# First layer: scores as row-group products of 32 rows for each head, no spread q, PSUM dealt anew, unrolled with the order of work laid out anew

## What was changed

The spread q and its four copies on ScalarE go. The scores of a chunk are four products, one for each head, with 32 rows (partitions 32 hd to 32 hd + 31 of kt and qt) and 128 columns, each head into a PSUM bank of its own: scores lie in columns 0 to 255 of banks 4 to 7, the output in columns 256 to 511 of banks 4 and 5, the transposed output and the projection in 256 to 511 of 6 and 7. VectorE masks all eight in one instruction. The loop is gone: every engine runs all rounds written out, with an order of stages of its own, and a unit's stages are spread over more rounds (TensorE works on h of unit n, q, k and scores of n - 2, output of n - 3 and projection of n - 5 in round n). SyncE issues all sixteen loads of x at once and then the later layers' weights. The sums themselves stay the same.

```diff
@@ tiles and PSUM
-        v, gc, qx = each("v", [P, CH, 256]), each("gc", [P, CH, 256]), each("qx", [P, CH, 4, P])
-        ktok, S, am = each("ktok", [P, P]), each("S", [P, 256]), each("am", [P, CH, 4, P])
...
+        am, = each("am", [P, 4, CH, P])
...
-        a_ps = lambda c: ps[:, 4 + c, :]
-        o_ps = ps[:, 6, :]
-        oT_ps, out_ps = ps[:, 7, :], ps[:, 7, 0:256]
+        a_ps = ps[:, 4:8, 0:256]
+        o_ps, o_all = lambda c: ps[:, 4 + c, 256:512], ps[:, 4:6, 256:512]
+        oT_ps, out_ps = ps[:, 6:8, 256:512], ps[:, 6, 256:512]
+        causal8 = C["causal"].unsqueeze(1).unsqueeze(1).to_broadcast([P, 4, CH, P])
...
-        def q_of_head(j, hd):
-            rows = slice(32 * hd, 32 * hd + 32)
-            return qx[j][rows, :, hd, :], qt[j][rows, :].rearrange("p (c t) -> p c t", c=CH)
@@ SyncE
+            for u in range(UNITS):
+                sp.dma_start(x[:, u * CH:u * CH + CH, :], x_dram[u:u + 1].rearrange("s (c p) d -> p (s c) d", p=P)
+                             ).then_inc(s_x[u], 16)
            load_later_weights(sp)
...
@@ TensorE, before: order of a body (scores)
-                    pe.wait_ge(s_qx, b + 1)
-                    nc.tensor.matmul(a_ps(0), kt[bj][:, 0:P], qx[bj][:, 0, :, :], start=True, stop=True).then_inc(s_a, 1)
...
-                    nc.tensor.matmul(a_ps(1), kt[bj][:, P:256], qx[bj][:, 1, :, :], start=True, stop=True).then_inc(s_a, 1)
@@ TensorE, after: one round, whole
+            for n in range(UNITS + 5):
+                if 0 <= n - 2 < UNITS:
+                    u = n - 2
+                    if u > 0:
+                        pe.wait_ge(s_S, u)
+                    nc.tensor.matmul(q_ps, wqk[:, 0:P], hT[u % 2][:, :], start=True, stop=True)
+                    nc.tensor.matmul(k_ps, wqk[:, P:256], hT[u % 2][:, :], start=True, stop=True).then_inc(s_qk, 1)
+                if n < UNITS:
+                    u = n
+                    pe.wait_ge(s_h, u + 1)
+                    if u > 0:
+                        pe.wait_ge(s_zm, u)
+                    for ch in range(CH):
+                        last = nc.tensor.transpose(hT_ps[:, P * ch:P * ch + P], h[u % 2][:, ch, :], C["ident"])
+                    last.then_inc(s_hTt, 1)
+                if 0 <= n - 5 < UNITS:
+                    u = n - 5
+                    pe.wait_ge(s_on, u + 1)
+                    if u > 0:
+                        pe.wait_ge(s_x1, u)
+                    pe.wait_ge(s_am, min(u + 3, UNITS))
+                    for ch in range(CH):
+                        for half in range(2):
+                            last = nc.tensor.transpose(oT_ps[:, ch, P * half:P * half + P], on[u % 2][:, ch, P * half:P * half + P], C["ident"])
+                    last.then_inc(s_oTt, 1)
+                if 0 <= n - 3 < UNITS:
+                    u = n - 3
+                    pe.wait_ge(s_am, u + 1)
+                    for ch in range(CH):
+                        for hd in range(4):
+                            nc.tensor.matmul(o_ps(ch)[:, 64 * hd:64 * hd + 64], am[u % 2][:, hd, ch, :], v[u % 2][:, ch, 64 * hd:64 * hd + 64],
+                                             start=(hd == 0), stop=False, skip_group_check=True)
+                    nc.tensor.matmul(o_ps(1), qt[u % 2][:, P:256], S[u % 2][:, :], start=False, stop=True, skip_group_check=True).then_inc(s_o, 1)
+                if 0 <= n - 2 < UNITS:
+                    u = n - 2
+                    pe.wait_ge(s_kt, u + 1)
+                    nc.tensor.transpose(kt_ps, kt[u % 2][:, 0:P], C["ident"]).then_inc(s_ktT, 1)
+                if 0 <= n - 5 < UNITS:
+                    u = n - 5
+                    pe.wait_ge(s_oT, u + 1)
+                    for ch in range(CH):
+                        for half in range(2):
+                            last = nc.tensor.matmul(out_ps[:, P * ch:P * ch + P], oT[u % 2][:, ch, P * half:P * half + P], won[:, half, :],
+                                                    start=(half == 0), stop=(half == 1))
+                    last.then_inc(s_out, 1)
+                if n < UNITS:
+                    u = n
+                    pe.wait_ge(s_hT, u + 1)
+                    nc.tensor.matmul(z_ps, w12[:, :], hT[u % 2][:, :], start=True, stop=True).then_inc(s_z, 1)
+                if 0 <= n - 2 < UNITS:
+                    u = n - 2
+                    pe.wait_ge(s_ktok, u + 1)
+                    nc.tensor.matmul(u_ps, ktok[u % 2][:, :], v[u % 2][:, 0, :], start=True, stop=True).then_inc(s_u, 1)
+                if n < UNITS:
+                    u = n
+                    if u > 0:
+                        pe.wait_ge(s_vv, u)
+                    for ch in range(CH):
+                        last = nc.tensor.matmul(v_ps[:, 256 * ch:256 * ch + 256], hT[u % 2][:, P * ch:P * ch + P], wvg[:, 0:256], start=True, stop=True)
+                    last.then_inc(s_v, 1)
+                if 0 <= n - 2 < UNITS:
+                    u = n - 2
+                    if u > 0:
+                        pe.wait_ge(s_og, u)
+                    if u >= 3:
+                        pe.wait_ge(s_x1, u - 2)
+                    for ch in range(CH):
+                        for hd in range(4):
+                            rows = slice(32 * hd, 32 * hd + 32)
+                            last = nc.tensor.matmul(a_ps[:, hd, P * ch:P * ch + P], kt[u % 2][rows, P * ch:P * ch + P], qt[u % 2][rows, P * ch:P * ch + P],
+                                                    start=True, stop=True)
+                    last.then_inc(s_a, 1)
+                if n < UNITS:
+                    u = n
+                    if u > 0:
+                        pe.wait_ge(s_gc, u)
+                    for ch in range(CH):
+                        last = nc.tensor.matmul(g_ps[:, 256 * ch:256 * ch + 256], hT[u % 2][:, P * ch:P * ch + P], wvg[:, 256:512], start=True, stop=True)
+                    last.then_inc(s_g, 1)
@@ ScalarE, the spread of q
-                if has_a:
-
-                    act.wait_ge(s_qt, a + 1)
-                    for hd in range(4):
-                        last = nc.scalar.activation(*q_of_head(j, hd), ACT.Copy)
-                    last.then_inc(s_qx, 1)
@@ VectorE, after: the units of a round and its first half
+            for n in range(UNITS + 8):
+                if 0 <= n - 8 < UNITS:
+                    u = n - 8
+                    dve.wait_ge(s_out, u + 1)
+                    xs = x[:, u * CH:u * CH + CH, :]
+                    V.tensor_tensor(xs, xs, two_chunks(out_ps), ALU.add).then_inc(s_x1, 1)
+                if 0 <= n - 3 < UNITS:
+                    u = n - 3
+                    dve.wait_ge(s_za, u + 1)
+                    V.tensor_scalar(zm[u % 2][:, :], z_ps, b2, 0.0, ALU.add, ALU.min).then_inc(s_zm, 1)
+                if 0 <= n - 4 < UNITS:
+                    u = n - 4
+                    dve.wait_ge(s_dl, u + 1)
+                    V.tensor_scalar(dc[u % 2][:, :], dl[u % 2][:, :], CLAMP, None, ALU.min).then_inc(s_dc, 1)
+                if 0 <= n - 5 < UNITS:
+                    u = n - 5
+                    dve.wait_ge(s_u, u + 1)
+                    V.scalar_tensor_tensor(S[u % 2][:, :], u_ps, dS[u % 2][:, 0:1], C["headmask"], ALU.mult, ALU.mult).then_inc(s_S, 1)
+                if 0 <= n - 5 < UNITS:
+                    u = n - 5
+                    dve.wait_ge(s_a, u + 1)
+                    V.tensor_tensor(am[u % 2][:, :, :, :], a_ps.rearrange("p h (c t) -> p h c t", c=CH), causal8, ALU.mult).then_inc(s_am, 1)
...
+                if 0 <= n - 5 < UNITS:
+                    u = n - 5
+                    dve.wait_ge(s_sq, u + 1)
+                    dve.wait_ge(s_gg, u + 1)
+                    V.tensor_tensor(og[u % 2][:, :, :], o_all, gg[u % 2][:, :, :], ALU.mult).then_inc(s_og, 1)
```

More of the change, by code:

```diff
@@ L133, in gla_phase @@
 def gla_phase(nc, io, C, x_dram, x1_dram, load_later_weights):
-    UNITS, CH = 16, 2
+    UNITS, CH = SEQ, 2
     GATE, SCALE, CLAMP = 1.0 / 16.0, 32.0 ** -0.5, 16.0 * 80.0
@@ L141, in gla_phase @@
         sem = PhaseSemaphores(nc, ctx, "gla_")
-        each = lambda name, shape: [sb(f"{name}{j}", shape) for j in range(2)]
+        each = lambda names, shape: ([sb(f"{name}{j}", shape) for j in range(2)] for name in names.split())
         x = sb("x", [P, UNITS * CH, D])
@@ L147, in gla_phase @@
         w12, won = sb("w12", [P, P]), sb("won", [P, 2, D])
[L149 to L155, removed]
-        v, gc, qx = each("v", [P, CH, 256]), each("gc", [P, CH, 256]), each("qx", [P, CH, 4, P])
-        ktok, S, am = each("ktok", [P, P]), each("S", [P, 256]), each("am", [P, CH, 4, P])
-        ge, gl, gs, gg = (each(k, [P, CH, 256]) for k in ("ge", "gl", "gs", "gg"))
-        sq, ss, sv, rr = each("sq", [P, CH * 256]), each("ss", [P, 8]), each("sv", [P, 8]), each("rr", [P, 8])
-        og, on, oT = each("og", [P, CH, 256]), each("on", [P, CH, 256]), each("oT", [P, 4, P])
+        st, = each("st", [P, CH, 6])
+        mv, = each("mv", [P, CH, 2])
```

(198 more changed lines are left out.)

184 lines of the change are left out of this document (removed).

## The program it belongs to

```python
def gla(x, Wq, Wk, Wv, Wg, gk_w1, gk_w2, gk_b2, g_norm_w, Wo):  # x: 16 x 256 x 128, 4 heads
    q, k, v = heads(x @ Wq, 32) * 32 ** -0.5, heads(x @ Wk, 32), heads(x @ Wv, 64)
    gk = heads(log_sigmoid(x @ gk_w1 @ gk_w2 + gk_b2) / 16.0, 32)
    def step(S, inp):                   # for each of 256 tokens, S is 32 x 64 for each head
        S = S * exp(g_t)[..., None] + k_t[..., None] * v_t[..., None, :]
        return S, einsum('bhk,bhkv->bhv', q_t, S)
    o = scan(step)
    g = x @ Wg
    o = o * rsqrt(mean(o * o) + EPS) * g_norm_w * (g * sigmoid(g))
    return o @ Wo
```

## Where the time went without the edit

| | before |
|---|---|
| median of 3 | 927.47 us |
| the profiled execution | 928.28 us, span 926.5 us |
| last residual sum of the first layer | ends at 210.8 us |
| first instruction of the next layer's loads | 214.8 us |
| busy in the span: PE, DVE, ACT, POOL | 77%, 65%, 62%, 52% |
| granted TensorE clock, 50 to 170 us | 1.00 |

### Profiler output for the unedited kernel

How to read it: one execution, slowest core, us unless ns; L and a number is a source line. 1 busy time by engine, 2 the same in 40 slices (tenths; PEclk the granted TensorE clock), 3 DMA queues, 4 the chain that set the end, 5 groups by cost and what they waited for, 6 DMA issues and landing times. The chain is left out here.

```text
span 926.5 us, 18588 instructions
## 1 busy us (share of the span) xinstructions
PE 712.4 (77%) x5024; PEld 598.1 (65%) x5024; DVE 604.5 (65%) x2219; ACT 573.4 (62%) x1495; POOL 486.1 (52%) x702
## 2 busy tenths in 40 slices
PE   2888888875999982699705887897499999539991
PEld 2666666654777761699604776776477777329991
DVE  2566666652788873277716899888258888625773
ACT  3577777753777760566326888888367777327760
POOL 3255555541366653077755677665226666403775
PEclk9799999996999995799957999999789999659996
DMA  3910000001110013566130000000121100056631
GB/s 123 332 55 12 11 11 11 12 18 50 60 35 34 34 36 80 163 183 178 41 108 1 6 13 12 19 12 18 33 64 42 39 35 34 35 121 200 196 90 31
DMA packets 53126, 59.97 MB, mean 65 GB/s; under 512 B 5984, under 2 KB 43616, under 8 KB 52800
## 3 DMA queue, kind: packets, MB, share of 16 engines
q1 hardware_dynamic: 46192, 43.89, 16.4%
q0 software_dynamic: 5568, 13.54, 4.3%
q10 hardware_dynamic: 1296, 1.71, 0.7%
HBM read 39.28 MB, written 20.89 MB: 65 GB/s over the span
## 5 line engine op out<-in xcount | busy, mean ns | idle before, releaser
L1063 ACT ACTIVATE experts_hh<-experts_ps,experts_wst 128x128 f32<-128x128 f32 x312 | 83.0, 410 | 45.0 <-PE experts_ps L1006 45.0
L1006 PE MATMUL experts_ps<-experts_yT,experts_wst 128*128 128x128 f32 x624 | 78.4, 287 | 4.1 <-ACT experts_yT L1069 4.1
L1006 PEld LDWEIGHTS experts_ps<-experts_yT,experts_wst 128*128 128x128 f32 x624 | 76.3, 203 | 5.2 <-ACT experts_yT L1069 5.2
L727 POOL DMA_INDIRECT scratch_rows<-att_row,att_dest x64 | 65.8, 1029 | 25.0 <-issue 14.6
L1032 PE MATMUL experts_ps<-ffn_w,experts_hh 128*128 x624 | 73.2, 275 | 0.3 <-issue 0.2
L675 ACT ACTIVATE ffn_q_spread<-att_ps,ffn_weights 32x256 f32<-32x256 f32 x128 | 59.6, 465 | 19.6 <-PE att_ps L597 18.2
L1032 PEld LDWEIGHTS experts_ps<-ffn_w,experts_hh 128*128 128x128 f32 x624 | 71.2, 192 | 0.7 <-issue 0.7
L634 PEld LDWEIGHTS att_ps<-att_kT,ffn_q_spread 128*128 128x128 f32 x512 | 59.9, 192 | 12.0 <-issue 9.9
L634 PE MATMUL att_ps<-att_kT,ffn_q_spread 128*128 128x32 f32 x512 | 61.9, 275 | 2.0 <-ACT att_v L681 1.7
L717 POOL TENSOR_SCALAR att_ve<-att_mv 128x2 f32<-128x2 f32 x32 | 10.1, 317 | 81.5 <-DVE att_mv L797 81.5
L685 ACT ACTIVATE ffn_probs_spread<-att_ps 32x256 f32<-32x256 f32 x128 | 47.4, 371 | 6.1 <-PE att_ps L610 4.9
(11 more groups left out here) (270 smaller groups left out, 2357.2 us busy)
## 6 DMA issues: line engine op xcount, KB each, us to landing
experts_wst<-in_w1b_dram SPq DMA_DIRECT2D x34, 322.0 KB, 3.3
experts_row<-scratch_rows SPq DMA_DIRECT2D x78, 128.5 KB, 2.2
att_x<-x SPq DMA_DIRECT2D x64, 64.0 KB
ffn_w1b<-in_w1b_dram SPq DMA_DIRECT2D x1, 2576.0 KB, 14.8
gla_x<-in_x_dram SPq DMA_DIRECT2D x16, 128.0 KB, 2.1
ffn_w<-in_w_dram SPq DMA_DIRECT2D x1, 2048.0 KB, 8.7
x<-gla_x SPq DMA_DIRECT2D x16, 128.0 KB, 1.8
rk_x<-x_rows SPq DMA_DIRECT2D x16, 128.0 KB, 2.5
```

Of the source, the lines that this page charges most:

```text
L727: G_.indirect_dma_start(F["scratch_rows"], bass.IndirectOffsetOnAxis(ap=dest[dj][:, t:t + 1], axis=0), row[dj][:, t, :], None).then_inc(s_ ...
L1006: last = nc.tensor.matmul(hh_ps[j][:, P * f:P * f + P], wst[n % STAGES][j][:, P * f:P * f + P], yT[:, j, :], start=True, stop=True)
L1063: last = nc.scalar.activation(hh[k][:, j, f, :], hh_ps[j][:, P * f:P * f + P], ACT.Relu, bias=w[j][:, DF + f:DF + f + 1])
```

## Measured

Change in run time: -5.1%.

The changed kernel takes 882.27 us (880.60 to 882.77), the kernel before beside it 929.39: ratio 0.9492, interval 0.9453 to 0.9532. The last residual sum of the first layer starts at 163.2 us instead of 210.4: 47.2 us, as much as the medians differ (47.1 us). What follows takes the same time to within 1 us: from that point to the end of the span 716.1 us before and 717.1 after.

A forecast was written before the change was run, and what follows sets the result against it. Latency, not one engine, bounded the old round; the new one takes 9.2 us, set by TensorE or shared banks. About 16 rounds save 2.2 us each, 35 us, less 10 us for two longer-lived rounds: 902 us, range 884 to 918.

The forecast's parts named there:

- a chain of waits: Full round of the first layer, old kernel: no engine limits by itself; latency along dependent work fills the 11.38 us round.
- the next unit's gate product and decay: Old round's last link: behind the scores on in-order engines comes the next unit's gate product, whose decay starts the next turn.
- the filling rounds: First rounds of the first layer: not priced apart, counted among about 16 rounds that save 2.2 us each, 35 us.
- The full round: First layer, new order: 9.2 us instead of 11.38, set by TensorE (8.5 to 10 us) or a turn through shared banks.
- a turn of about that length through the shared PSUM banks: New round's alternative limit: mask, output product, squares, gating, next scores through shared banks, parts summing to 7.5 to 9 us.
- The score products: Eight products of 128 columns on TensorE: 2.1 us one after another, perhaps a quarter if four row groups run side by side.
- the copies' place: Four copies of q, 1.69 us together, come off ScalarE and off the chain that starts with the decay.
- the two longer-lived rounds: End of the first layer: a unit lives two rounds longer, nearly empty, about 5 us each, giving back 10 us.
- The other side: Row groups run serially with exposed weight loads, shared banks stall TensorE: round 11.4 us, whole 937; slower by over 1%: 0.04.

## Looking back

### Why the prediction was wrong in size

The direction and the mechanism were right, the size was not: 902 us were forecast, 25 us of gain, with 884 as the low end; 882.27 were measured, 47.1 us of gain.

**Main cause of the gain.** The prediction said that in a full round of the old order no engine is the limit, that a chain of waits is, and that spreading a unit over more rounds cuts it. This is what the runs show. In the old order a whole circle lies inside one round, on engines that work in order: ScalarE writes the next unit's normalized h and behind it the exponentials of the decay; VectorE scales q and k with them; ScalarE copies q into the spread tile; TensorE multiplies the scores; VectorE masks them and behind that takes the statistics of x; GpSimd makes the constants of the normalization (nm) of these, and they release the next h. Rows of the kernel before:

```profile
87.51 0.23 POOL L376 TENSOR_SCALAR gla_ve<-gla_mv 128x2 f32<-128x2 f32 x1 [4.54 <-DVE gla_mv L429]
...
89.42 0.29 DVE L443 TENSOR_SCALAR gla_dc<-gla_dl 128x256 f32<-128x256 f32 x1
...
89.60 0.20 POOL L379 TENSOR_TENSOR gla_nm<-gla_nmean,gla_rs 128x2 f32<-128x2 f32 x1 [0.18 <-POOL gla_rs L378]
...
90.01 0.88 ACT L344 ACTIVATE gla_h<-gla_x,gla_nm,gla_rs 128x128 f32 x2 [2.15 <-POOL gla_nm L379]
...
91.62 0.42 DVE L451 SCALAR_TENSOR_TENSOR gla_qt<-gla_ps,gla_eq 128x256 f32<-128x256 f32 x1 [1.58 <-ACT gla_dS L351]
```

The prediction closed the circle through the next unit's gate product and decay. The rows close it through GpSimd: ScalarE sat idle 2.15 us until nm was there, while the clamped decay (dc) had ended at 89.71 us, 0.1 us before nm, and its exponentials stand behind h in any case. So the kind of limit was right and its last link was not. In the new order the links lie in different rounds, h no longer waits for GpSimd in the full rounds, and TensorE runs without a gap, busy 20.00 of 20 us. TensorE now sets the round: longer score products alone, on 128 rows instead of 32, took it from 8.19 to 9.12 us.

Of the 47.2 us that the first layer ends earlier, 5.3 come from writing the loop out alone (with it the last residual sum came at 205.1 us instead of 210.4). From there the order is worth 28.9 us with the old work: with the copies put back and products of 128 rows the new order ended at 176.2. It is worth 20.4 us with the light work: the old order, written out, without the copies and with products of 128 columns, ended at 183.6, the new kernel at 163.2. Copies gone and shorter products are worth 21.5 us in the old order and 13.0 in the new. The two overlap by 8.5 us, as one expects where both shorten the same circle. What in the new layout does it, the interleaving alone or also the mask in one instruction (1.23 us where two of 0.69 were needed) and the new banks, was not taken apart, and no run moved a single link of the circle. The early loads of x can be left out for the full rounds: in the kernel before all sixteen had been issued by 25.4 us, and its waits between 13 and 57 and between 60 and 130 us name none of them.

**The step that failed most: the filling rounds.** The prediction charged all of about 16 rounds with one saving, 2.2 us, so 8.8 us for the first four. They saved 21.3 us together (43.3 to 22.0). In the old order a round with two or three stages present still walks the circle, and it was even longer than a full one: h started at 18.50, 31.80 and 45.13 us, 13.3 us apart. Part of that is TensorE's clock. Between 30 and 50 us it was granted 0.83 on average in the kernel before, while TensorE waited, and 1.00 in the kernel after; a wide score product took 2.08 us there and 1.13 in the full rounds. Two rows of the kernel before stand for it, then the fifth h in the new order with all of the old work, and in the old order written out:

```profile
30.00:50.00 20.00, 15.96 (x72) 11.11 (x70) 10.57 (x29) 11.96 (x31) 9.22 (x12) 0.83 0.99 353
...
35.95 2.08 PE L252 MATMUL gla_ps<-gla_qx,gla_kt 128*128 128x512 f32 x2 [1.18 <-ACT gla_qx L356]
...
37.21 0.86 ACT L324 ACTIVATE gla_h<-gla_x,gla_nm,gla_rs 128x128 f32<-128x128 f32 x2
...
54.97 0.88 ACT L343 ACTIVATE gla_h<-gla_x,gla_nm,gla_rs 128x128 f32<-128x128 f32 x2 [1.82 <-POOL gla_nm L378]
```

In the new order a half-empty round is short: the first four took 4.2, 4.8, 5.5 and 7.5 us. Most of the 21.3 us is the order: with the old work the four rounds took 42.0 us in the old order, written out, and 24.2 in the new one (first h at 13.0 in both); with the light work 35.2 and 22.0. Of the 22 us of gain that the forecast missed, this step holds 12.5 and the next 11.3; the rest goes 2 us the other way.

**The full round: mis-sized.** The prediction summed TensorE's work of a round to 8.5 to 10 us and took 9.2, or a turn of about that length through the shared PSUM banks; 8.19 were measured, set by TensorE, which waits for no such turn. The score products were bounded between 2.1 us (one after another) and a quarter of that; they take 0.73 us. Over the eleven rounds from the fifth unit's h to the last one's the saving was 35.5 us, 3.2 a round instead of 2.2. The score products are most of the difference. With products of 128 rows in the new order the time from the scores to the next product was 1.79 us (90.75 to 92.54) instead of 0.66 (90.91 to 91.57), the round 9.12 us, close to the forecast, and the end 176.2 with the copies and 175.4 without.

**Right: the copies' place.** The prediction took the four copies of q off ScalarE and off the chain. It is the chain (the circle above) that matters: put back in the new order, with products of 128 rows, they cost 0.8 us of end, which single executions hardly tell from nothing, since they fall into an idle stretch of 1.53 us a round; taken out of the old order they gave 17.7 us, about half of it in the filling rounds, where TensorE's granted clock was higher too.

**Right in part by luck: what the two longer-lived rounds give back.** The prediction said that a unit lives two rounds longer and that these cost 5 us each. From the last unit's h to the end the kernel after takes 38.9 us against 29.3, so 9.6, and its last two rounds took 4.4 us each. But they ran at the lower clock, after TensorE had sat idle 1.43 us at 148 us:

```profile
150.00:163.20 13.20, 10.67 (x42) 8.86 (x42) 2.13 (x4) 1.79 (x3) 4.56 (x5) 0.50 0.07 20
...
161.09 2.07 PE L249 MATMUL gla_ps<-gla_won,gla_oT 128*128 128x128 f32 x8 [0.69 <-ACT gla_oT L342]
```

These four projection products took 1.06 us in the full rounds. In the new order with products of 128 rows the last round but one took 3.02 us, at a granted clock of 1.00. An estimate from it: at that clock the two rounds cost 6 us, not 10.

**The other side** that the prediction allowed for was a round that stays at 11.4 us through exposed weight loads or shared banks. Neither showed. An idle of 0.33 us a round stands before the row groups' weight loads, as against none when the same products use 128 rows. In TensorE's products the change to 32 rows and back costs 0.2 us a round: from the products just before to the scores it is 0.96 us (89.95 to 90.91) where it is 0.86 with 128 rows, and the products just behind them hold 0.97 us (91.57 to 92.54) instead of 0.86. The Trainium skill's "TensorEngine Tiling (Array Packing)", Key Properties, says that a change of tiling mode drains TensorE. The trace fits that, with this 0.2 us, but no run separates a drain from another cause.

### What to carry to other kernels

When engines take turns being idle and none is full, trace one value once around the loop: if the whole circle lies inside one round, its length is the round, and moving its links into different rounds can be worth more than taking work away (here 20.4 to 28.9 us against 13.0 to 21.5). Which link closes the circle is read from the wait that ended last, here GpSimd's constants of the normalization. Price the filling rounds and the emptying rounds apart from the full ones; here they carried 21.3 us of gain and 9.6 us of loss. A cost on the circle (17.7 us for four copies) can be nearly free once the circle is cut (0.8 us).

### What the runs showed of the hardware

- Eight products of 32 rows and 128 columns, dealt over four row groups and four banks, took 0.73 us; the same eight on 128 rows took 1.95 us, 2.7 times as long. The Trainium skill's "TensorE: Matmul & The Clock Gate", Part 3, states that small matmuls on different row groups run concurrently and gives 3.07 times for four tiles of 512 columns. The trace agrees in kind and is a little lower, at a quarter of the columns.
- TensorE's busy time in a stretch did not tell its granted clock. In the old order with both savings of work, full rounds showed 0.91 and 0.83 in 20 us stretches in which it was busy 17.3 us, and 1.00 in one in which it was busy 16.3 (141 to 161 us); the kernel before was granted 1.00 at 17.1. With the loop written out as well, rounds took 9.8 us at 1.00 and 10.2 at 0.83. The score products of both these runs work on zeros, and what made the clock fall stays open.
- In the last rounds of the kernel after the granted clock fell to 0.50, after an idle of 1.43 us at 148 us, and was 0.50 from 150 to 163 us although TensorE was busy 10.7 of 13.2 us; four projection products took 2.07 us there and 1.06 in the full rounds.
